# A decoded feed-forward layer behind the attention heads, its weights decoded inside the heads' slots

## The chip, the core and the metric

One core of a Trainium2 chip runs the kernel. TensorE does the matrix products, VectorE, ScalarE and GpSimd (POOL in the profile) the elementwise work, and SyncE (SP) issues most of the DMAs. Each engine works through its own program strictly in order, and semaphores tie the programs together. The metric is the time of one execution in microseconds (us).

## What is computed

Two transformer layers on x of 2 x 1024 rows and 256 columns. Cut to what matters:

```python
x1 = attention(norm(x))            # 16 heads of 128, rotary, causal mask, sign(s) * exp(|s| - max|s|)
W_g, W_u, W_d = lut[gate_idx], lut[up_idx], lut[down_idx]   # 16 values, indices of 4 bits
y = (silu(n @ W_g.T) * (n @ W_u.T)) @ W_d.T                 # 256 -> 688 -> 256
h = x + x1 + b_O + y
# then a second layer: gated linear attention and a ternary feed-forward layer
```

Here n is the normalised x, which the attention and the feed-forward layer of the first block both read. Both add to the same sum (`acc`), so neither needs the other's result. Every float32 operand of most products is split into a high and a low part (`_hi`, `_lo`), and a product is made of three matmuls: hi*hi, hi*lo, lo*hi (`split_products`, lines 73 to 80).

## The kernel before

The kernel runs three blocks one after the other, each ended by a barrier of all engines: `front_block` (line 83), `heads_block` (line 431), `back_block` (line 1041).

**Front.** x comes in four groups of 512 rows (line 173), while ScalarE's queue loads the whole index table `idx`, 4288 columns of int32 (line 183): 1376 for gate, 1376 for up, 1536 for down. VectorE makes the statistics of all four groups, then scales all four (line 318). TensorE transposes them (line 382), ScalarE and VectorE split them into `xt_hi` and `xt_lo` (lines 193, 347). Then twelve pieces of 344 or 384 columns are decoded: VectorE takes the four bits of the index out (`bits`, line 292), ScalarE and GpSimd make eight candidates lut[2j] + bit0 * (lut[2j+1] - lut[2j]) (lines 207, 248), VectorE picks among them by bits 1 to 3 with seven copy_predicated (line 362), ScalarE and GpSimd split the result into `w_hi` and `w_lo` (lines 231, 271). The layer's four groups follow, the first of them between the pieces: gate and up (six steps of twelve matmuls), Silu (line 218), the product (line 329), its split (lines 220, 255), the down products (lines 400 to 402), and the addition to `acc` (line 337). GpSimd also adds the bias b_O to `acc` (line 266).

**Heads.** A unit is one head of one batch; there are 32, and each has a slot, `slot(u)`, written out by hand for every engine. Within a slot the engines work on three units at once: projections and rotation of the next unit (first argument 1), scores, signs, masks and exps of the present one (0), the value and output products of the one before (-1). The order on each engine is fixed by its last lines: ScalarE 706 to 711, GpSimd 791 to 795, VectorE 911 to 919, TensorE 1022 to 1029. What the steps do:

- `score(0, j)` (TensorE) makes row block j, `sign(0, j)` (ScalarE, line 640) its sign, `mask(0, j)` (GpSimd, line 762) its causal mask, `magnitudes(0, j)` (VectorE, line 824) the magnitudes and their maximum, `negate` the negative maximum, `exp` (line 649) the exponentials, `mult` (GpSimd, line 770) sign times exp, `total` (line 658) the sum, `transposes` (TensorE, line 974) and `weights_t` (VectorE, line 873) the transposed weights.
- `project(1, m)` makes K and Q in two halves each and V, `rotate(1, m)` (VectorE, lines 850, 853), `rotation_sum` (GpSimd, line 777), `qk_upper` (ScalarE, line 670) and `qk_lower` (GpSimd, line 787) rotate and split them; a `rotate` waits for the `qk_lower` two steps before (line 847).
- `value_product(-1, c)`, `z_upper` (ScalarE, line 703), `z_lower` (VectorE, line 892), `output` and `add_out` (VectorE, line 906) finish a unit. `reciprocals` (lines 881, 884) invert the sums.
- Four PSUM banks are shared in turn by the 26 jobs of the list `JOBS` (line 449): job n takes the bank of job n - 4, and TensorE waits until the consumer of that job is done (`take_bank`, line 531). So transposes(0,3), job 14, waits for z_lower(-1,1), which empties job 10; transposes(-1,11), job 6, waits for z_lower(-1,0); the second V projection, job 19, for add_out(-1,0).

SP loads a head's weights a head ahead (lines 563 to 572).

**Back.** The second layer; it reads `acc` and is not touched.

## Time and profile before

| | |
|---|---|
| median of 3 runs | 1390.38 us (1390.24 to 1391.41) |
| the profiled execution | 1392.2 us, its span 1390.3 us |
| TensorE busy, of the span | 1230.5 us (89%) |
| VectorE / GpSimd / ScalarE busy | 1103.6 / 991.3 / 862.2 us |
| mean granted TensorE clock | 0.95 of full |

The span is the time from the first to the last instruction of the profiled execution, and all sums below are made against it. "Busy" is time in which an engine has an instruction in hand. In the timelines of the section with the rows, the number in brackets is how long the engine was idle before the instruction, and who released it. Engines of the rows: PE is TensorE, PEld its weight loads, DVE is VectorE, ACT ScalarE, POOL GpSimd; a q behind the name is the engine's queue of instructions.

### The profile page before, as it was taken

The numbers are of one execution on the slowest core, as the hardware profiler recorded it, in microseconds if no ns is written. First come the engines' busy times: TensorE is split into PE (matmuls) and PEld (weight loads), VectorE is DVE, ScalarE is ACT, GpSimd is POOL, SyncE is SP. The second block draws the span as 40 slices with busy tenths as digits, with TensorE's granted clock in tenths as the row PEclk, the third lists the DMA queues.
The fourth block names the chain that finished last, engine by engine and source line by source line (L and its number), as shares of the span: only waits on it lengthen the run. The fifth ranks groups of instructions, "written<-read, shape, count | busy, mean of one in ns | idle before, by whom it ended". The sixth has DMA issues, their size and how long they took to land. (4 is left out here: it accounts for less than half of the span.)

```text
span 1390.3 us, 21029 instructions
## 1 busy us (share of the span) xinstructions
PE 1230.5 (89%) x6466; PEld 983.0 (71%) x6466; DVE 1103.6 (79%) x2420; ACT 862.2 (62%) x1717; POOL 991.3 (71%) x928
## 2 busy tenths in 40 slices
PE   1257987999999999999999999999999999816798
PEld 1236875788777778877777887777788777515688
DVE  5984125788888888888888888888888887597874
ACT  2663223777767677776767777666777776416633
POOL 2564326888888888888888888888888887360464
PEclk9977998999999999999999999999999999957979
DMA  5000000000000000000000000000000000020001
GB/s 177 0 1 1 0 13 0 16 1 16 1 16 16 2 16 1 16 1 17 16 1 16 2 16 1 16 16 1 16 1 16 1 5 1 0 95 1 0 1 61
DMA packets 11677, 20.74 MB, mean 15 GB/s; under 512 B 1329, under 2 KB 7985, under 8 KB 11569
## 3 DMA queue, kind: packets, MB, share of 16 engines
q1 hardware_dynamic: 10992, 17.14, 3.9%
q10 hardware_dynamic: 576, 2.26, 0.4%
q8 instruction: 55, 0.90, 0.3%
q14 instruction: 54, 0.43, 0.1%
HBM read 17.30 MB, written 2.10 MB: 14 GB/s over the span
## 5 line engine op out<-in xcount | busy, mean ns | idle before, releaser
L770 POOL TENSOR_TENSOR a_g<-a_g,a_e 128x128 f32<-128x128 f32 (+7 forms) x256 | 365.3, 1427 | 52.0 <-ACT a_e L649 50.2
L640 ACT ACTIVATE a_g<-a_scores 128x128 f32<-128x128 f32 (+7 forms) x256 | 166.2, 649 | 174.2 <-PE a_scores L79 123.2
L991 PE MATMUL a_bank<-a_wt,a_v 128*128 128x512 f32 (+3 forms) x768 | 266.2, 490 | 2.3 <-DVE a_wt L873 1.3
L649 ACT ACTIVATE a_e<-a_e,a_nmax 128x128 f32<-128x128 f32 (+7 forms) x256 | 197.1, 770 | 88.0 <-DVE a_nmax L834 88.0
L873 DVE COPY a_wt<-a_bank 128x512 f32<-128x512 f32 (+3 forms) x384 | 209.0, 551 | 21.7 <-PE a_bank L974 18.4
L991 PEld LDWEIGHTS a_bank<-a_wt,a_v 128*128 128x128 f32 x768 | 139.6, 191 | 101.2 <-issue 80.8
L824 DVE CUSTOM_DVE_ANT_0 a_e<-a_scores,a_g 128x128 f32<-128x128 f32 (+7 forms) x256 | 190.0, 751 | 10.9 <-POOL a_g L762 6.4
L853 DVE SCALAR_TENSOR_TENSOR a_rot_b<-a_bank,a_bias,a_sin 64x512 f32<-64x512 f32 x256 | 191.9, 750 | 3.7
L974 PE MATMUL a_bank<-ident,a_g 128*128 128x128 f32 x1152 | 184.9, 274 | 6.9 <-DVE a_z_lo L892 3.3
L777 POOL TENSOR_TENSOR a_rot_a<-a_rot_a,a_rot_b 128x512 f32<-128x512 f32 x128 | 164.8, 1287 | 24.4 <-DVE a_rot_b L853 24.4
L762 POOL TENSOR_TENSOR a_g<-a_g,a_tri 128x128 f32<-128x128 f32 x256 | 117.8, 460 | 84.8 <-ACT a_g L640 83.5
L77 PE MATMUL a_bank<-xt_hi,a_w_hi 128*128 128x512 f32 x384 | 168.0, 437 | 11.3 <-DVE a_rot_b L853 7.7
L658 ACT ACTIVATE a_e<-a_g 128x128 f32<-128x128 f32 (+7 forms) x256 | 172.7, 675 | 1.1 <-POOL a_g L770 1.1
L974 PEld LDWEIGHTS a_bank<-ident,a_g 128*128 128x128 f32 x1152 | 139.9, 140 | 36.9 <-issue 27.3
L787 POOL TENSOR_TENSOR a_qk_lo<-a_rot_a,a_qk_hi 128x512 fp32r<-128x512 f32 x128 | 165.0, 1289 | 0.7 <-ACT a_qk_hi L670 0.7
L79 PE MATMUL a_bank<-xt_hi,a_w_lo 128*128 128x512 f32 x384 | 154.1, 401 | 0.0
L78 PE MATMUL a_bank<-xt_lo,a_w_hi 128*128 128x512 f32 x384 | 153.7, 400 | 0.0
L850 DVE SCALAR_TENSOR_TENSOR a_rot_a<-a_bank,a_bias,a_cos 128x512 f32<-128x512 f32 x128 | 95.7, 748 | 59.0 <-POOL a_qk_lo L787 42.3
L77 PE MATMUL a_scores<-a_qk_hi 128*128 128x512 f32 (+3 forms) x384 | 138.4, 360 | 1.9 <-DVE a_top L824 1.5
L79 PE MATMUL a_scores<-a_qk_hi,a_qk_lo 128*128 128x512 f32 (+3 forms) x384 | 133.2, 347 | 0.0
L78 PE MATMUL a_scores<-a_qk_lo,a_qk_hi 128*128 128x512 f32 (+3 forms) x384 | 132.8, 346 | 0.0
L906 DVE SCALAR_TENSOR_TENSOR acc<-a_bank,a_rec,acc 128x256 f32<-128x256 f32 x256 | 111.8, 479 | 20.1 <-PE a_bank L1019 19.3
(209 smaller groups left out, 2572.4 us busy)
## 6 DMA issues: line engine op xcount, KB each, us to landing
a_raw<-in_w_qkv SPq DMA_DIRECT2D x16, 385.5 KB, 3.0
acc<-in_x SPq DMA_DIRECT2D x4, 512.0 KB, 12.0
a_raw_o<-in_w_o SPq DMA_DIRECT2D x16, 128.0 KB, 2.9
out<-acc SPq DMA_DIRECT2D x4, 512.0 KB, 2.9
f_idx<-in_idx ACTq DMA_DIRECT2D x2, 688.0 KB, 6.8
f_idx<-in_idx ACTq DMA_DIRECT2D x1, 768.0 KB, 9.8
b_w_in<-in_w_in SPq DMA_DIRECT2D x1, 768.0 KB, 6.9
b_w_raw<-in_w_fc SPq DMA_DIRECT2D x1, 640.0 KB, 3.9
```

The source lines that it names most:

```text
L77: pe.matmul(out, whi, xhi, start=(i == 0), stop=False, **flags)
L78: pe.matmul(out, whi, xlo, start=False, stop=False, **flags)
L79: last = pe.matmul(out, wlo, xhi, start=False, stop=(i == n - 1), **flags)
L640: act.activation(g[:, j % 4, 0:(j + 1) * P], scores[j % 2][:, 0:(j + 1) * P], ACT.Sign).then_inc(sign_done, 1)
L649: act.activation(r, r, ACT.Exp, bias=nmax[:, w.batch, t:t + 1], scale=1.0).then_inc(exp_done, 1)
L658: act.activation(e[:, t % 4, 0:(t + 1) * P], g[:, t % 4, 0:(t + 1) * P], ACT.Abs, accum_out=den[:, w.batch, t:t + 1]).then_inc(sum_done, 1)
L770: pool.tensor_tensor(a, a, e[:, t % 4, 0:(t + 1) * P], ALU.mult).then_inc(mult_done, 1)
L824: dve.tensor_tensor_reduce(e[:, j % 4, 0:(j + 1) * P], scores[j % 2][:, 0:(j + 1) * P], g[:, j % 4, 0:(j + 1) * P], SCALE, 0.0, ALU.mult, ...
L853: last = dve.scalar_tensor_tensor(out=rot_b[b:b + 64, m % 2, :], in0=ps[a:a + 64, :], scalar=bias[a:a + 64, mat:mat + 1], in1=sin[a:a + 64 ...
L873: dve.tensor_copy(wt[half][:, a:b, col:col + P], src).then_inc(wt_done, 1)
L974: last = pe.transpose(bank[:, (k - a) * P:(k - a + 1) * P], g[:, t % 4, k * P:(k + 1) * P], ident[:, :])
L991: last = pe.matmul(bank[:, a:CH], v[:, w.batch, k, :], wt[c][:, k, a:CH], start=(k == 0), stop=(k == 4 * c + 3))
```

## The change

`front_block` is split. `norm_block` keeps the norm, with each group scaled before the next one's statistics, and loads no indices. The first head's data are requested at once behind x. `heads_block` decodes the weights: `idx` is cut into 29 pieces of 148 columns (the last has 144). In slot n SP loads piece n + 1 and stores piece n - 2; VectorE makes the bits of piece n behind z_lower(-1,1) and ScalarE its eight candidates, in four pairs between sign(0,7) and qk_upper(1,3); in slot n + 1 VectorE selects by three copy_predicated of 592, 296 and 148 elements a row, ScalarE makes the high part and GpSimd the low part, and in slot n + 2 both are stored to `w_scr` in device memory. GpSimd makes no candidates any more. At the start of the last slot with a unit (slot 31) GpSimd issues four loads that bring gate and up back into on-chip memory (`w_gate` over the decoder's buffers, `region_a` over batch 0's q and k). `ffn_block` then computes the layer behind the heads, for all four groups in one go, and loads the down weights at its start. Otherwise the layer's loops are the same. The queries and keys of the two batches are two tensors now instead of one.

```diff
-def front_block(nc, x, idx, lut, b_o, ident_d, acc, xt_hi, xt_lo, ident, load_first_head):
+WG = KT * INTER
+WCOLS = 2 * WG + IT * D
+PIECE = 148
+PIECES = [(a, min(PIECE, WCOLS - a)) for a in range(0, WCOLS, PIECE)]
+NCAND = LUT // 2
+def norm_block(nc, x, lut, b_o, ident_d, acc, xt_hi, xt_lo, ident, lut_sb, dlut, load_first_head):
...
-            sp.dma_start(lut_sb[:, :], lut[0, :].partition_broadcast(P)).then_inc(lut_in, 16)
             x_v = x.rearrange("(g t p) d -> g p t d", p=P, t=TG)
             for g in range(G):
                 sp.dma_start(acc[:, g * TG:(g + 1) * TG, :], x_v[g]).then_inc(x_in[g], 16)
+            sp.dma_start(lut_sb[:, :], lut[0, :].partition_broadcast(P)).then_inc(lut_in, 16)
             sp.dma_start(bo[:, :], b_o[0, :].partition_broadcast(P)).then_inc(bo_in, 16)
-
-            sp.wait_ge(xn_done, G)
             load_first_head(sp)
...
-            for i, (a, b) in enumerate(((0, WG), (WG, 2 * WG), (2 * WG, WCOLS))):
-                act.dma_start(idx_sb[:, a:b], idx[:, a:b]).then_inc(idx_in[i], 16)
...
+            for g in range(3):
+                roots(g)
+            upper(0)
+            roots(3)
+            for g in range(1, G):
+                upper(g)
...
+            for g in range(G):
+                pool.wait_ge(xn_done, g + 1)
+                t = acc[:, g * TG:(g + 1) * TG, :]
+                pool.tensor_tensor(t, t, bo[:, :].unsqueeze(1).to_broadcast([P, TG, D]),
+                                   ALU.add).then_inc(bo_done, 1)
...
+            statistics(0)
+            for g in range(G):
+                normalise(g)
+                if g + 1 < G:
+                    statistics(g + 1)
+                if g:
+                    lower(g - 1)
+            lower(G - 1)
...
+def ffn_block(nc, w_scr, acc, xt_hi, xt_lo, w_gate, w_up, w_gu_in, gu_in_need):
...
+            for n, t in enumerate((wd_hi, wd_lo)):
+                pool.dma_start(t[:, :, :].rearrange("p a b -> p (a b)"),
+                               w_scr[n, :, 2 * WG:WCOLS]).then_inc(wd_in, 16)
...
+            pe.wait_ge(w_gu_in, gu_in_need)
...
 def heads_block(nc, w_qkv, w_o, acc, xt_hi, xt_lo, ident, raw, raw_o, tri, cos, sin,
-                raw_in, raw_o_in, tri_in, tables_in):
+                raw_in, raw_o_in, tri_in, tables_in, idx, lut_sb, dlut, w_scr, region_a, region_b, w_gate, w_gu_in):
...
+        qk1 = sb("a_qk1", [P, 4 * S], F32R)
+        qk = [t[:, 0:4 * S].rearrange("p (part m s) -> p part m s", part=2, m=2) for t in (region_a, qk1)]
+        qk_hi, qk_lo = [t[:, 0, :, :] for t in qk], [t[:, 1, :, :] for t in qk]
+        idx_p = region_b[:, 0:PIECE].bitcast(I32)
+        bit = region_b[:, PIECE:5 * PIECE].bitcast(I32).rearrange("p (b n) -> p b n", b=4)
+        cand = region_b[:, 5 * PIECE:13 * PIECE].rearrange("p (j n) -> p j n", j=NCAND)
+        dec_hi = region_b[:, 13 * PIECE:14 * PIECE].bitcast(F32R)
+        dec_lo = region_b[:, 14 * PIECE:15 * PIECE].bitcast(F32R)
...
+                n = 2 * u.h + u.o
+                if 0 <= n - 2 < NP:
+                    store_piece(n - 2)
+                if 0 <= n + 1 < NP:
+                    load_piece(n + 1)
+            def load_piece(m):
+                off, cols = PIECES[m]
+                wait(sp, bits_done, 2 * m)
+                sp.dma_start(idx_p[:, 0:cols], idx[:, off:off + cols]).then_inc(idx_in, 16)
+            def store_piece(m):
+                off, cols = PIECES[m]
+                sp.wait_ge(dhi_done, m + 1)
+                sp.dma_start(w_scr[0, :, off:off + cols], dec_hi[:, 0:cols].bitcast(F32)).then_inc(dec_out, 16)
+                sp.wait_ge(dlo_done, m + 1)
+                sp.dma_start(w_scr[1, :, off:off + cols], dec_lo[:, 0:cols].bitcast(F32)).then_inc(dec_out, 16)
...
+                def candidates(j0, j1):
+                    m = 2 * u.h + u.o
+                    if not 0 <= m < NP:
+                        return
+                    cols = PIECES[m][1]
+                    act.wait_ge(bits_done, 2 * m + 1)
+                    wait(act, dhi_done, m)
+                    wait(act, dlo_done, m)
+                    for j in range(j0, j1):
+                        act.activation(cand[:, j, 0:cols], bit[:, 0, 0:cols], ACT.Identity,
+                                       bias=lut_sb[:, 2 * j:2 * j + 1],
+                                       scale=dlut[:, j:j + 1]).then_inc(cand_done, 1)
+                def decoded_hi():
+                    m = 2 * u.h + u.o - 1
+                    if not 0 <= m < NP:
+                        return
+                    cols = PIECES[m][1]
+                    act.wait_ge(sel_done, 3 * m + 3)
+                    wait(act, dec_out, 32 * m)
+                    act.activation(dec_hi[:, 0:cols], cand[:, 0, 0:cols], ACT.Copy).then_inc(dhi_done, 1)
                 total(-1, 6); weights_o_hi(-2); sign(0, 1); total(-1, 7); z_upper(-1, 0); exp(0, 0)
                 sign(0, 2); qk_upper(1, 0); sign(0, 3); exp(0, 1); total(0, 0); sign(0, 4)
-                exp(0, 2); qk_upper(1, 1); exp(0, 3); total(0, 1); sign(0, 5); total(0, 2); exp(0, 4)
+                exp(0, 2); qk_upper(1, 1); decoded_hi(); exp(0, 3); total(0, 1); sign(0, 5); total(0, 2); exp(0, 4)
                 z_upper(-1, 1); sign(0, 6); exp(0, 5); total(0, 3); weights_qk_hi(1); values_t(1, 0)
-                sign(0, 7); exp(0, 6); values(1, 0); qk_upper(1, 2); values_t(1, 1); total(0, 4)
-                sign(1, 0); weights_v_hi(1); values(1, 1); exp(0, 7); total(0, 5); qk_upper(1, 3)
+                sign(0, 7); candidates(0, 2); exp(0, 6); values(1, 0); qk_upper(1, 2); candidates(2, 4)
+                values_t(1, 1); total(0, 4); candidates(4, 6)
+                sign(1, 0); weights_v_hi(1); values(1, 1); exp(0, 7); total(0, 5); candidates(6, 8); qk_upper(1, 3)
...
+                def decoded_lo():
+                    m = 2 * u.h + u.o - 1
+                    if not 0 <= m < NP:
+                        return
+                    cols = PIECES[m][1]
+                    pool.wait_ge(dhi_done, m + 1)
+                    pool.tensor_tensor(dec_lo[:, 0:cols], cand[:, 0, 0:cols], dec_hi[:, 0:cols].bitcast(F32),
+                                       ALU.subtract).then_inc(dlo_done, 1)
+                def load_gate_up(region, off):
+                    for i in range(2):
+                        pool.dma_start(region[:, i * WG:(i + 1) * WG],
+                                       w_scr[i, :, off:off + WG]).then_inc(w_gu_in, 16)
+                if 2 * u.h + u.o == 2 * H - 1:
+                    pool.wait_ge(dec_out, 32 * NP)
+                    load_gate_up(w_gate, 0)
+                    pool.wait_ge(scores_done, (u + -1).count(8, 8))
+                    load_gate_up(region_a, WG)
                 mask(0, 1); weights_o_lo(-2); rotation_sum(1, 0); mask(0, 2); weights_v_lo(0)
                 mult(0, 0); qk_lower(1, 0); mask(0, 3); mult(0, 1); rotation_sum(1, 1); mask(0, 4)
-                rotation_sum(1, 2); qk_lower(1, 1); mult(0, 2); mask(0, 5); mult(0, 3); mult(0, 4)
+                rotation_sum(1, 2); qk_lower(1, 1); decoded_lo(); mult(0, 2); mask(0, 5); mult(0, 3); mult(0, 4)
                 mask(0, 6); mult(0, 5); weights_qk_lo(1); mask(0, 7); rotation_sum(1, 3); mult(0, 6)
                 mask(1, 0); qk_lower(1, 2); mult(0, 7); qk_lower(1, 3)
...
+                def bits():
+                    m = 2 * u.h + u.o
+                    if not 0 <= m < NP:
+                        return
+                    cols = PIECES[m][1]
+                    dve.wait_ge(idx_in, 16 * m + 16)
+                    wait(dve, cand_done, NCAND * m)
+                    wait(dve, sel_done, 3 * m)
+                    for b in range(4):
+                        last = dve.tensor_scalar(bit[:, b, 0:cols], idx_p[:, 0:cols], 1 << b, None,
+                                                 ALU.bitwise_and)
+                        if b in (0, 3):
+                            last.then_inc(bits_done, 1)
+                def select(b):
+                    m = 2 * u.h + u.o - 1
+                    if not 0 <= m < NP:
+                        return
+                    cols = PIECES[m][1]
+                    step = 1 << (b - 1)
+                    dve.wait_ge(bits_done, 2 * m + 2)
+                    dve.wait_ge(cand_done, NCAND * (m + 1))
+                    if b > 1:
+                        dve.wait_ge(sel_done, 3 * m + b - 1)
+                    pairs = cand[:, :, 0:cols].rearrange("p (k two s) n -> p k two s n", two=2, s=step)[:, :, :, 0, :]
+                    k = NCAND // (2 * step)
+                    dve.copy_predicated(pairs[:, :, 0, :], bit[:, b, 0:cols].unsqueeze(1).to_broadcast([P, k, cols]),
+                                        pairs[:, :, 1, :]).then_inc(sel_done, 1)
                 weights_t(-1, 7); magnitudes(0, 0); rotate(1, K0); negate(0, 0); weights_t(-1, 8)
                 z_lower(-1, 0); weights_t(-1, 9); magnitudes(0, 1); rotate(1, Q0); negate(0, 1)
-                reciprocals(-1, 1); magnitudes(0, 2); weights_t(-1, 10); weights_t(-1, 11)
-                negate(0, 2); rotate(1, K1); magnitudes(0, 3); magnitudes(0, 4); negate(0, 3)
+                select(1); reciprocals(-1, 1); magnitudes(0, 2); weights_t(-1, 10); weights_t(-1, 11)
+                negate(0, 2); select(2); rotate(1, K1); magnitudes(0, 3); select(3); magnitudes(0, 4); negate(0, 3)
                 rotate(1, Q1); weights_t(0, 0); negate(0, 4)
-                magnitudes(0, 5); weights_t(0, 1); negate(0, 5); z_lower(-1, 1); weights_t(0, 2)
+                magnitudes(0, 5); weights_t(0, 1); negate(0, 5); z_lower(-1, 1); bits(); weights_t(0, 2)
                 weights_t(0, 3); magnitudes(0, 6); add_out(-1, 0); negate(0, 6); reciprocals(0, 0)
                 add_out(-1, 1); weights_t(0, 4); magnitudes(0, 7); weights_t(0, 5); add_out(-1, 2)
...
+        w_scr = nc.dram_tensor("w_scr", [2, P, WCOLS], F32, kind="Internal").ap()
+        with ExitStack() as ffn_ahead:
+            region_a = ffn_ahead.enter_context(nc.sbuf_tensor("region_a", [P, 4 * S], F32R))
+            with nc.sbuf_tensor("w_gate", [P, 2 * WG], F32R) as w_gate:
+                pass
+            region_b = ffn_ahead.enter_context(nc.sbuf_tensor("region_b", [P, 2 * WG], F32))
+            w_gu_in = ffn_ahead.enter_context(nc.semaphore("w_gu_in"))
...
+                norm_block(nc, x, lut, b_o, ident_d, acc, xt_hi, xt_lo, ident, lut_sb, dlut, load_first_head)
+                heads_block(nc, w_qkv, w_o, acc, xt_hi, xt_lo, ident, raw, raw_o, tri, cos, sin,
+                            raw_in, raw_o_in, tri_in, tables_in, idx, lut_sb, dlut, w_scr,
+                            region_a, region_b, w_gate, w_gu_in)
+            ffn_block(nc, w_scr, acc, xt_hi, xt_lo, w_gate, region_a, w_gu_in, 64)
```

## Rows read from the trace of the kernel before

**Rows 1.** Windows, heads stage: length, then busy us (count) by engine, granted clock, DMA

```profile
203.00:1216.60 1013.60, 989.80 (x5248) 778.78 (x5248) 862.36 (x1984) 706.09 (x1409) 834.19 (x816) 0.99 0.03 9
```

**Rows 2.** Timeline, the front: start us, length us, engine, line, what, [idle before]

```profile
1.19 4.82 SPq L173 DMA_DIRECT2D acc<-in_x  x4
...
10.21 1.40 DVE L303 BATCH_NORM_STATS2 f_stats<-acc 128x6 f32<-128x256 f32 x4 [6.30 <-DMA acc<-in_x]
...
25.02 2.06 DVE L292 TENSOR_SCALAR f_bit<-f_idx 128x344 int32<-128x344 int32 x8
29.46 1.29 DVE L347 TENSOR_TENSOR xt_lo<-f_gate,xt_hi 128x512 fp32r<-128x512 f32 x2 [2.38 <-ACT xt_hi L193]
...
203.03 0.63 ACT L595 ACTIVATE a_w_hi<-a_raw 128x512 fp32r<-128x512 f32 x1 [8.80 <-PEq L90]
```

**Rows 3.** Windows, one slot of the heads

```profile
592.70:623.00 30.30, 30.30 (x167) 24.20 (x166) 26.97 (x63) 22.31 (x46) 26.00 (x26) 1.00 0.01 2
```

**Rows 4.** ScalarE: two rows of the timeline; the group of one line, 240 to 1170

```profile
615.08 1.03 ACT L640 ACTIVATE a_g<-a_scores 128x1024 f32<-128x1024 f32 x1 [0.40 <-PE a_scores L79]
...
625.85 0.59 ACT L703 ACTIVATE a_z_hi<-a_bank 128x512 fp32r<-128x512 f32 x1
...
L692 ACT ACTIVATE a_v<-a_bank 128x512 f32<-128x512 f32 x62 | 36.8, 594 | 12.2 <-PE a_bank L1003 12.2
```

**Rows 5.** Timeline of VectorE in the same slot and the next

```profile
596.53 0.55 DVE L873 COPY a_wt<-a_bank 128x384 f32<-128x384 f32 x1
...
606.98 0.75 DVE L850 SCALAR_TENSOR_TENSOR a_rot_a<-a_bank,a_bias,a_cos 128x512 f32<-128x512 f32 x1 [1.18 <-POOL a_qk_lo L787]
...
611.15 0.69 DVE L892 TENSOR_TENSOR a_z_lo<-a_bank,a_z_hi 128x512 fp32r<-128x512 f32 x1
...
626.47 0.69 DVE L892 TENSOR_TENSOR a_z_lo<-a_bank,a_z_hi 128x512 fp32r<-128x512 f32 x1 [0.53 <-ACT a_z_hi L703]
```

**Rows 6.** Timeline of TensorE in the same slot

```profile
597.08 1.03 PE L974 MATMUL a_bank<-ident,a_g 128*128 128x128 f32 x8
...
612.34 0.60 PE L974 MATMUL a_bank<-ident,a_g 128*128 128x128 f32 x4
```

**Rows 7.** Timeline of VectorE: the layer's additions to acc

```profile
176.15 1.22 DVE L337 TENSOR_TENSOR acc<-acc,f_down 128x1024 f32<-128x1024 f32 x1 [7.93 <-PE f_down L402]
...
201.50 1.22 DVE L337 TENSOR_TENSOR acc<-acc,f_down 128x1024 f32<-128x1024 f32 x1 [7.93 <-PE f_down L402]
```

**Rows 8.** Timeline of TensorE early in the back

```profile
1272.42 0.63 PE L79 MATMUL b_kvb<-b_w_in_hi,b_yt_lo 128*128 128x512 f32 x1
...
1275.91 0.39 PE L79 MATMUL b_kvb<-b_w_in_hi,b_yt_lo 128*128 128x512 f32 x1
```

**Rows 9.** Timeline of ScalarE: candidates, and copies of 512 and 256 columns

```profile
61.38 2.92 ACT L207 ACTIVATE f_cand<-f_bit,f_lut,f_dlut 128x344 f32<-128x344 int32 x5
...
613.48 0.62 ACT L595 ACTIVATE a_w_hi<-a_raw 128x512 fp32r<-128x512 f32 x1
...
624.24 0.40 ACT L605 ACTIVATE a_wo_hi<-a_raw_o 128x256 fp32r<-128x256 f32 x1
```

**Rows 10.** Timeline, VectorE and GpSimd while the front decodes

```profile
34.73 3.98 DVE L292 TENSOR_SCALAR f_bit<-f_idx 128x344 int32<-128x344 int32 x4
...
40.26 1.38 DVE L362 COPY_PREDICATED f_cand<-f_bit,f_cand 128x344 f32<-128x344 int32 x3
...
75.92 1.64 DVE L362 COPY_PREDICATED f_chosen<-f_bit,f_cand 128x344 f32<-128x344 int32 x1
...
35.20 0.91 POOL L271 TENSOR_TENSOR f_w_lo<-f_chosen,f_w_hi 128x344 fp32r<-128x344 f32 x1 [2.52 <-ACT f_w_hi L231]
36.07 2.44 POOL L266 TENSOR_TENSOR acc<-acc,f_bo 128x1024 f32<-128x1024 f32 x1
...
75.75 1.39 POOL L255 TENSOR_TENSOR f_ht_lo<-f_h,f_ht_hi 114x512 fp32r<-114x512 f32 x1 [2.39 <-ACT f_ht_hi L220]
```

**Rows 11.** One line's instructions: shortest/median/longest ns, first and last start

```profile
L881 DVE TENSOR_SCALAR a_den_eps<-a_den x64: 157/301/759, 250.2 to 1202.7; 128x4 f32<-128x4 f32 x64
```

More of the change, by code:

```diff
@@ new lines, in norm_block @@
+        x_in = [sem(f"n_x_in{g}") for g in range(G)]
+        ident_in = sem("n_ident_in")
+        bo_in = sem("n_bo_in")
+        lut_in = sem("n_lut_in")
+        stats_done = sem("n_stats_done")
+        var_done = sem("n_var_done")
+        std_done = sem("n_std_done")
+        rstd_done = sem("n_rstd_done")
+        xn_done = sem("n_xn_done")
+        xt_tr = sem("n_xt_tr")
+        xt_hi_done = sem("n_xt_hi_done")
+        xt_lo_done = sem("n_xt_lo_done")
+        bo_done = sem("n_bo_done")
@@ L240, in _ @@
+            roots(3)
+            for g in range(1, G):
+                upper(g)
         @block.gpsimd
         def _(pool):
-            def candidates(m):
-                cols = PIECES[m][1]
-                pool.wait_ge(bits_done, 4 * m + 1)
-                if m >= 2:
-                    pool.wait_ge(sel_done, 7 * (m - 1))
-                for j in range(ACT_CANDS, LUT // 2):
-                    pool.tensor_scalar(candidate(m, j, cols), bit[:, m % 2, 0, 0:cols], dlut[:, j:j + 1],
-                                       lut_sb[:, 2 * j:2 * j + 1], ALU.mult, ALU.add).then_inc(pcand_done, 1)
```

359 lines of the change are left out of this document (135 added, 224 removed).

## The prediction

> **What bounds the kernel now.** I read the busy shares by stage first. The heads stage runs from 203.0 to 1216.6 us with TensorE busy for 989.8 of 1013.6 us [rows 1]; the stage before it, the front, ends where ScalarE starts on the first head's weights at 203.03 [rows 2]. So three stages stand in a row: 203.0 us of front, 1013.6 of heads, 173.7 of back (1390.3 less 1216.6). Then one slot of the heads, 592.7 to 623.0: it lasts 30.30 us, TensorE is busy for all of it at the full granted clock, VectorE for 26.97, GpSimd for 26.00 and ScalarE for 22.31 [rows 3]. By these sums a slot has room: 3.3 us on VectorE, 4.3 on GpSimd, 8.0 on ScalarE. The order of time inside the slot tells more, since every engine takes its work strictly in order.
>
> **The loop hidden behind TensorE.** ScalarE starts sign(0,7) at 615.08 and reaches z_upper(-1,0) of the next slot at 625.85; in those 10.8 us its only wait is for TensorE ahead of values, 12.2 us in 30.5 slots, so 0.40 a slot [rows 4]. Its 8 us of idle time lie in the other half of the slot. VectorE waits 0.53 us for that z_upper, then runs z_lower(-1,0) at 626.47. In the slot before, from the end of z_lower(-1,0), where weights_t starts at 596.53, it has only one real wait, 1.18 us for qk_lower(1,1) of GpSimd at 606.98, before z_lower(-1,1) at 611.15 [rows 5]. This is done at 611.84 and frees the bank in which TensorE starts transposes(0,3) at 612.34 [rows 6]; behind these on TensorE stands score(0,7), and its end releases sign(0,7). That closes a loop of one slot through ScalarE (second half), VectorE (first half) and TensorE. Its whole slack is about 0.5 us at the bank and 0.4 in ScalarE's run. The kernel is bound by TensorE, but this loop is nearly as long.
>
> **Front and norm.** The decode and the first pass of the layer leave the front, and norm_block remains. Before, x lands at 10.21 and the last group is normalised at 25.02, where the first bits start: 14.8 us [rows 2]. Now idx (2.1 MB of the traffic) doesn't compete, so I put the first x at 6 us (bounds 4 and 10). VectorE's three xt_lo groups now stand between the norms (3 x 1.29 us by the pair at 29.46), and three scales wait some 0.4 us each for a bias addition of GpSimd: 6 + 14.8 + 3.9 + 1.2 = 25.9. The last group's transposes, copies and subtractions, some 3.3 us, and the block's end bring the first head to 29.5 (26 to 34) instead of 203.03: **-173.5 us**.
>
> **The layer behind the heads.** Its cadence is that of the additions to acc, 25.35 us a group (176.15 to 201.50) [rows 7]. TensorE feeds them without a break, so four groups are 101.4, plus 0.3 for the entry, 1.5 for the last addition and its hand-over, and 2 for a slow TensorE clock after the thin end of the heads (0 to 4; after such a pause in the back a 512-column matmul takes 0.63 us at 1.2 GHz, 0.39 at 2.4 [rows 8]): **+105.2 us**. The back is unchanged. The Silu table load stands in ScalarE's wait for the first gate, and wd arrives while gate and up run, which take 16.7 us (25.35 less the down products' 8.6).
>
> **Loads and stores.** SP gets 29 index loads and 58 stores, each for buffers used a slot later: free, with a slot of 30 us as cover. If a store came late, decoded_hi would wait with exp(0,3), four totals and the rest of ScalarE queued behind. The four loads of w_gate and region_a are issued on GpSimd at the head of slot 31, ahead of mask(0,1). No DMA issued by GpSimd is in this trace; 0 to 1.2 us each by the issues on SP (four in 4.82 us [rows 2]), I take **+2 us**. Sum without the slots: 1390.3 - 173.5 + 105.2 + 2 = **1324.0**. So the change pays as long as each of its 29 pieces costs a slot less than 66.3 / 29 = **2.3 us**.
>
> **What a piece costs a slot.** *ScalarE.* Five candidates of 344 columns take 2.92 us, a start every 0.57. A copy of 256 columns takes 0.40 us and one of 512 0.62, so 0.86 ns a column [rows 9]; 196 columns fewer leave 0.40 us. Eight are 3.2 us, and all eight stand between sign(0,7) and qk_upper(1,3), thus inside the run without idle time. Its wait gives back 0.4: +2.8 until z_upper(-1,0). decoded_hi (0.3) falls in the half with room.
> *VectorE, select.* Three copy_predicated of 344 columns take 1.38 us from 40.26, a start every 0.43 [rows 10]; at an estimated 1 ns a column that is 0.68, 0.38 and 0.23 us for 592, 296 and 148 elements. select(1) and select(2) come ahead of rotate(1,K1) and delay it by 1.06 plus about 0.35 of waiting for a GpSimd operation in hand. select(3) comes after it, beside rotation_sum(1,2) and qk_lower(1,1), for which VectorE waits 1.18 us anyway: free. That is +1.4, of which the bank takes 0.5: +0.9.
> *VectorE, bits.* Four tensor_scalar, eight of which take 2.06 us at 344 columns [rows 2], so 0.15 us each at 148, if nothing stops them. But at 34.73 four of them take 3.98 us: GpSimd runs 0.91 us from 35.20 and 2.44 from 36.07, and the third and the fourth end only with these. The copy_predicated of 75.92 takes 1.64 instead of 0.5, beside GpSimd's 1.39 us from 75.75 [rows 10]. The small tensor_scalar that each slot has twice shows the same inside the heads: 157 ns at best, 301 median, 759 at most [rows 11]. So an operation of either kind waits until GpSimd's present one ends, and lets the next one in. GpSimd is busy for 86% of a slot, with operations up to 2.4 us. bits() comes behind z_lower(-1,1), when mult(0,4), mask(0,6) and mult(0,5) run almost without gaps. Behind it wait weights_t(0,2), magnitudes(0,6) and negate(0,6), and for this exp(0,6) on ScalarE, inside the run again. With 1.4 us for bits the maximum arrives just as ScalarE has done candidates(0,2); each further operation of 1.3 to 1.85 us that gets in ahead of the fourth (or third) bit comes on top. I count one such in every other slot, at 1.2 us since ScalarE's wait covers a part: +0.6 (0 to 2.6).
> *GpSimd.* decoded_lo is 0.5 us, between qk_lower(1,1) and mult(0,2), in its idle time.
> Together 2.8 + 0.9 + 0.6 = **4.3 us a slot**, 29 times: **+124.7 us**. TensorE's part is then stalls at tr(-1,11), score(0,4), transposes(0,3) and the bank of V1. 1324.0 + 124.7 = 1448.7, in the terms of the profiled span of 1390.3; the median of the runs is 1390.38, so I carry it over: **1449 us**.
>
> The Trainium skill, page "SBUF — State Buffer", section "Who interferes with whom", says that VectorE's 2-port modes (tensor_scalar among them), and VectorE instructions with two SBUF inputs against a GpSimd one that reads SBUF, take a shared pair of ports as an exclusive lock held for the whole instruction. By that rule, the trace agrees: 3.98 us for four bits, 1.64 for one copy_predicated. It speaks against this change, which puts seven such instructions a slot beside GpSimd's fullest stretches; its full price is rival C.
>
> **Rivals.** *A, the queues absorb it (faster).* If only sums counted, VectorE's 26.97 + 1.3 + 0.6 + 1.5 of waits = 30.4 fits the slot, and with 1 us for uneven fitting the time is 1324 + 29 = **1353**. For it: the idle sums, and that magnitudes, masks and exps have slack of their own. Against it: ScalarE's run without idle time.
> *B, ScalarE's delay alone, about no change.* VectorE catches up, and only the bank of tr(-1,11) counts. The eight transposes starting at 597.08 [rows 6] have their second half some 0.9 us after z_lower(-1,0) was done at 596.6. Then 3.2 - 0.4 - 0.8 = 2.0 us a slot: 1324 + 58 = **1382**. It is also the floor if ScalarE's sum is right; it turns to a loss from 2.3 us.
> *C, the port decides.* If each of the four bits waits for a whole GpSimd operation (mean 26.00 us / 26 = 1.0) and the third select isn't free, 2.0 us more a slot: 6.3 x 29 = 183, **1507**.
> *D, a late landing*: the new DMAs don't make their slots, or the last-slot loads hold the layer up. No number of this trace speaks for more than 10 us; it is inside the range.
>
> **Chances.** Forecast (1415 to 1485) 0.52, A 0.14, B 0.12 (half of it faster), C 0.18, the rest 0.04. A measurement of this kernel tells about 0.2%, 2.8 us. Faster 0.20, same 0.03, slower 0.77. Range: cases B and C wholly, A at its slow end: 1368 to 1510.
>
> **What would show it.** Right: the norm block ends near 29 us; the layer behind the heads takes 104 to 107; slots 1 to 28 last 34 to 35 us and the last ones 30; ScalarE has no idle time from sign(0,7) to z_upper, VectorE waits for z_upper by 1 us or more, TensorE's idle time names a_z_lo, a_wt, acc or a_top, and L292's successor has a median far above 0.15 us. Wrong: a slot of 31 to 32 us with TensorE still at 30.3 busy of it (A); or candidates whose starts are 0.3 us apart instead of 0.40, which alone takes 23 us off the forecast.

## The result and the profile after

The changed kernel takes **1447.4 us**, the kernel before 1390.3 us beside it: 1.041 times as long (95% interval 1.038 to 1.044), slower by 4.1%. This is the median of three executions (1444.1, 1447.4 and 1451.5 us); a fourth, slow one took 3402.6 us and is left out, and with it the median of four would read 1449.4 us. The forecast was 1449 us, and it expected a loss. Its total came out within 2 us, less than the 7 us over which the three spread; the shares that it gave to the three kinds of decoding instruction did not, as the experiments show.

Windows of the changed kernel by stage (columns as in [rows 1]); the profiled execution took 1451.45 us, its span 1449.5 us:

```profile
0.00:31.00 31.00, 7.85 (x32) 6.28 (x32) 21.98 (x65) 6.21 (x13) 9.61 (x8) 1.00 0.37 127
31.00:1172.70 1141.70, 1038.69 (x5248) 778.04 (x5248) 979.29 (x2187) 796.44 (x1670) 855.59 (x849) 0.99 0.06 16
1172.70:1277.40 104.70, 103.10 (x576) 86.67 (x576) 21.48 (x29) 30.23 (x49) 32.08 (x26) 0.98 0.05 16
1277.40:1449.50 172.10, 116.48 (x610) 100.57 (x610) 129.51 (x211) 72.41 (x162) 73.25 (x44) 0.76 0.09 32
```

The front is 172 us shorter, the layer stands behind the heads with 104.7 us, and the heads, with the same 5248 matmuls as in [rows 1], take 1141.7 instead of 1013.6 us: 128.1 us more. VectorE has 203 instructions more there and GpSimd 33. One slot, from one z_upper(-1,0) to the next:

```profile
580.20:614.90 34.70, 31.56 (x162) 23.48 (x161) 31.16 (x69) 24.57 (x54) 26.39 (x28) 1.00 0.10 28
```

34.70 us against 30.30 in [rows 3], and TensorE idles for 3.1 of them at the full clock. Taken by the starts of sign(0,7) between 165 and 1000 us, the mean slot is 34.87 us, before it is 30.47. Slots of two kinds alternate, for in every other one ScalarE also splits the next head's weights: 30.30 and 30.70 us before. What ended the waits (200 to 1080 us; engine, tile and line <- releaser: us in total, times, longest):

```profile
PE a_bank L1008 <- DVE a_z_lo L895: 22.9, 50, 1.0
PE a_bank L1051 <- DVE a_wt L876: 14.7, 22, 0.7
PE a_bank L77 <- DVE acc L909: 12.5, 22, 0.6
PE a_scores L77 <- DVE a_top L827: 10.6, 26, 0.4
...
DVE a_z_lo L895 <- ACT a_z_hi L661: 42.0, 25, 2.0
...
ACT a_e L607 <- DVE a_nmax L837: 56.1, 73, 1.2
```

Nearly all of TensorE's waits name a result of VectorE. VectorE waits for z_upper (a_z_hi) up to 2.0 us at a time where [rows 5] had 0.53. The timeline of ScalarE and VectorE in this slot, the rows of the decoding and what stands next to them:

```profile
601.00 1.02 ACT L598 ACTIVATE a_g<-a_scores 128x1024 f32<-128x1024 f32 x1 [0.81 <-PE a_scores L79]
601.92 0.90 ACT L674 ACTIVATE region_b<-region_b,a_lut,a_dlut 128x148 f32<-128x148 int32 x2
603.98 1.05 ACT L607 ACTIVATE a_e<-a_e,a_nmax 128x896 f32<-128x896 f32 x1 [1.16 <-DVE a_nmax L837]
...
614.89 0.59 ACT L661 ACTIVATE a_z_hi<-a_bank 128x512 fp32r<-128x512 f32 x1
...
584.66 0.83 DVE L942 COPY_PREDICATED region_b<-region_b 128x592 f32<-128x592 int32 x1
...
587.78 0.48 DVE L942 COPY_PREDICATED region_b<-region_b 128x296 f32<-128x296 int32 x1
...
591.07 0.89 DVE L942 COPY_PREDICATED region_b<-region_b 128x148 f32<-128x148 int32 x1
...
598.01 3.01 DVE L924 TENSOR_SCALAR region_b<-region_b 128x148 int32<-128x148 int32 x4
...
615.52 0.69 DVE L895 TENSOR_TENSOR a_z_lo<-a_bank,a_z_hi 128x512 fp32r<-128x512 f32 x1 [1.32 <-ACT a_z_hi L661]
```

Two candidates in 0.90 us are starts 0.40 apart, as estimated. From sign(0,7) to z_upper(-1,0) ScalarE needs 13.89 us here and 14.59 in a slot in which it splits weights; before, these were 10.53 and 10.77 ([rows 4] shows one with weights). It has one gap of 1.16 us: exp(0,6) waits for a maximum that stands on VectorE behind the masks. These four masks take 3.01 us here and 1.32 us one slot on, at 632.65. The fourth mask alone makes the difference. Here and there it starts 1.09 us after the first, 0.03 us after a GpSimd multiplication has started, and it either ends only with that multiplication or gets through ahead of it:

```profile
599.08 1.86 POOL L753 TENSOR_TENSOR a_g<-a_g,a_e 128x768 f32<-128x768 f32 x1
599.11 1.92 DVE L924 TENSOR_SCALAR region_b<-region_b 128x148 int32<-128x148 int32 x1
...
633.72 1.97 POOL L753 TENSOR_TENSOR a_g<-a_g,a_e 128x768 f32<-128x768 f32 x1
633.74 0.22 DVE L924 TENSOR_SCALAR region_b<-region_b 128x148 int32<-128x148 int32 x1
```

### The profile page after: what moved, and what is told of

Same layout as the page of the kernel before. It is cut to its first block and busy times, and to the rows that moved or that the text cites. A ratio compares the mean times of both kernels' runs of the same rounds, so it can differ in the third digit from the quotient of the medians.

```text
span 1449.5 us, 21492 instructions
## 1 busy us (share of the span) xinstructions
PE 1266.1 (87%) x6466; PEld 971.6 (67%) x6466; DVE 1152.3 (79%) x2491; ACT 905.3 (62%) x1894; POOL 970.5 (67%) x927
## 5 line engine op out<-in xcount | busy, mean ns | idle before, releaser
L745 POOL TENSOR_TENSOR a_g<-a_g,a_tri 128x128 f32<-128x128 f32 x256 | 121.0, 473 | 169.0 <-ACT a_g L598 167.0
L1008 PE MATMUL a_bank<-ident,a_g 128*128 128x128 f32 x1152 | 191.7, 276 | 34.1 <-DVE a_z_lo L895 29.5
L876 DVE COPY a_wt<-a_bank 128x512 f32<-128x512 f32 (+3 forms) x384 | 205.9, 549 | 4.9 <-PE a_bank L1008 2.8
L616 ACT ACTIVATE a_e<-a_g 128x128 f32<-128x128 f32 (+7 forms) x256 | 173.5, 678 | 1.1 <-POOL a_g L753 1.1
L77 PEld LDWEIGHTS a_bank<-xt_hi,a_w_hi 128*128 128x128 f32 x384 | 73.4, 191 | 66.1 <-issue 51.5
L674 ACT ACTIVATE region_b<-region_b,a_lut,a_dlut 128x148 f32<-128x148 int32 (+1 forms) x232 | 105.1, 504 | 0.0
L895 DVE TENSOR_TENSOR a_z_lo<-a_bank,a_z_hi 128x512 fp32r<-128x512 f32 x64 | 44.2, 691 | 66.8 <-ACT a_z_hi L661 63.5
L1051 PE MATMUL a_bank<-a_wo_hi,a_z_hi 128*128 128x256 f32 x256 | 81.7, 319 | 17.1 <-DVE a_wt L876 16.3
```

What stands on the lines that cost most here:

```text
L77: pe.matmul(out, whi, xhi, start=(i == 0), stop=False, **flags)
L616: act.activation(e[:, t % 4, 0:(t + 1) * P], g[:, t % 4, 0:(t + 1) * P], ACT.Abs, accum_out=den[:, w.batch, t:t + 1]).then_inc(sum_done, 1)
L876: dve.tensor_copy(wt[half][:, a:b, col:col + P], src).then_inc(wt_done, 1)
L1008: last = pe.transpose(bank[:, (k - a) * P:(k - a + 1) * P], g[:, t % 4, k * P:(k + 1) * P], ident[:, :])
```

## The experiments

Every run keeps the moved layer, the norm block, the copy of the upper half, the lower half and all loads and stores. "Per piece" is a difference of times over 29. The runs of no_candidates spread over 14 us (1387.7 to 1401.8), those of the changed kernel over 7, those of the others over 5.3 at most, and the kernel before gave 1390.1 to 1391.8 us beside them; so a few us, or 0.1 to 0.2 us per piece, tell nothing.

### Leave out one row, or all three

```diff
 # no_candidates, ScalarE: candidates()
-if not 0 <= m < NP:
+if m != 0:
     return
 # no_bits, VectorE: bits()
-if not 0 <= m < NP:
+if m != 0:
     return
 # no_selects, VectorE: select(b)
+return
 # no_decode: all three edits
```

The waits on what is left out are adapted to match.

> ScalarE makes the eight candidates of piece 0 only; bits, selects, the copy of the upper half and the loads and stores stay in all 29 slots, so the other pieces are decoded from wrong candidates. The prediction's theory (VectorE waits for a z_upper that comes after ScalarE's row of eight): 2.8 us of the 4.3 us per slot go, slots of 34.95 - 2.8 = 32.1 us, 29 x 2.8 = 81 us in all, so 1449 - 81 = 1368 us (1360 to 1378). Rival, the port decides (the bits' waits for GpSimd and the blocked selects carry the loss): under 20 us go, so 1430 us or more.

> VectorE makes the four bit masks of piece 0 only; candidates, selects, copies, loads and stores stay in all 29 slots, so every piece is decoded from the first one's bits. The prediction's theory: the bits are worth 0.6 us per slot, 17 us in all, so 1432 us (1415 to 1440, since the row of four lasted 3.01 us in one slot and 1.32 us in the next). Rival, the port decides: their 1.3 to 3.0 us on VectorE come back whole, 2.2 us x 29 = 63 us, so 1386 us.

> VectorE does none of the three selects; candidates, bits, copies, loads and stores stay in all 29 slots, so each piece is left as its first candidate. The prediction's theory: 0.9 us per slot go, 26 us in all, so 1423 us (1408 to 1430). If the whole time of the three on VectorE (0.83 + 0.48 + 0.89 = 2.2 us) were on the path, 1386 us; if they lie in slack, 1445 us or more.

> Candidates and bits of piece 0 only and no selects at all; the two copies that split a piece and its load and store stay in all 29 slots. The prediction's theory: the slots go back to 30.5 us and the time to its base of 1324 us without the decoding (1318 to 1332). Rival, something else of the move slows the slots (the new buffers, the loads and stores, the copies): slots over 31 us and 1340 us or more.

Measured: no_decode 1328.8 us, no_candidates 1396.8, no_bits 1422.1, no_selects 1387.5. The **base is right**: 1328.8 against 1324, slots of 30.51 us in the mean, and one slot looks like [rows 3]:

```profile
610.17:640.47 30.30, 30.30 (x166) 24.23 (x165) 27.00 (x63) 22.63 (x48) 26.49 (x27) 1.00 0.01 2
```

So the copies, the lower halves, the loads and stores and the new buffers cost the slots nothing, and the decoding costs 1447.4 - 1328.8 = 118.6 us, 4.1 per piece (4.3 forecast). But the **split is wrong**. Without the candidates 51 us go, 1.7 per piece and not 2.8, between the two numbers expected; without the selects 60 us, 2.1 per piece and not 0.9, as if their whole 2.2 us were on the path; without the masks 25 us, 0.9 and not 0.6, inside the expected range. The three savings add up to 136 us, more than there is to save, so each row must also be measured alone.

### One row alone

```diff
 # only_candidates: bits() for piece 0 alone, select() returns
 # only_selects:    candidates() and bits() for piece 0 alone
 # only_bits:       candidates() for piece 0 alone, select() returns
```

> The eight candidates of every piece stay on ScalarE, with the copies, loads and stores; the four bit masks are made for piece 0 alone and no select is done, so VectorE has nothing of the decoding and the pieces are left as candidates. Theory 1 (the prediction's: ScalarE's row of eight delays z_upper, and VectorE and TensorE wait for it): 2.8 us per slot over the 1328.8 us without decoding, so 1410 us. Theory 2 (VectorE is full: slots grow by what VectorE gets beyond the some 3.6 us per slot that it has spare; its own decoding work took that spare time away): the candidates' delay is mostly absorbed, slots of 30.5 to 31.5 us, 1330 to 1358 us.

> The three selects of every piece stay on VectorE, with the copies, loads and stores; candidates and bits are made for piece 0 alone. Theory 1 (each term by itself): 0.9 us per slot over 1328.8, so 1355 us. Theory 2 (VectorE is full only when all three come together): 2.2 us of the 3.6 us spare are used, slots stay within 0.4 us of 30.5, so 1329 to 1342 us.

> The four bit masks of every piece stay, with the copies, loads and stores; candidates are made for piece 0 alone and no select is done. Of the three rows of the decoding the masks are the one that has not been alone yet. With the candidates present they added nothing (1387.5 against 1387.0 us), with the selects present 30 us (1396.8 against 1366.9). If VectorE's row of masks costs only together with the selects, as time that VectorE has to spare without them: 1329 to 1336 us. If the waits at the port cost by themselves (the row takes 3.01 us, 1.7 us more than the 1.32 us of a quiet one): 1.0 us per slot or more, 1358 us or more.

Measured: 1387.0, 1366.9 and 1351.9 us. Neither theory holds for any of the three. All eight combinations, in us over the 1328.8 without decoding:

```
masks              23.1        selects + masks      68.0
selects            38.1        candidates + masks   58.7
candidates         58.2        candidates + selects 93.3
                               all three           118.6
```

Alone they cost 0.8, 1.3 and 2.0 us per piece, and these sum to 119.4 us, as good as the 118.6. Theory 2 (VectorE full, each part free by itself) falls: its slots do not stay at 30.5 us with the selects alone (31.85), although VectorE's sum would fit.

Why they add up shows in TensorE's row. The time from each of its starts to the next, averaged over the slots from 350 to 1000 us and less the same in the run without decoding, grows by 0.1 us or more at these places alone (us a slot):

```
                        masks   selects   candidates   all three
V transposes                                 0.58         0.16
project(1,Q0)                                0.28         0.27
transposes(-1,11)                            0.82         0.83
project(1,Q1)                                0.37         0.38
score(0,4)                       0.58                     0.48
transposes(0,3)                  0.54                     0.39
project(1,V1)            0.40                             0.72
output(-1,2)             0.36                             0.73
the whole slot           0.78    1.32        2.06         4.34
```

Each kind stops TensorE at places of its own. With the candidates alone it waits for z_lower(-1,0) at transposes(-1,11), not for z_lower(-1,1) at transposes(0,3), and for a copy of ScalarE ahead of the V transposes:

```profile
596.68 0.60 PE L1009 MATMUL a_bank<-ident,a_g 128*128 128x128 f32 x4
...
604.70 0.63 PE L1038 MATMUL a_bank<-ident,a_vt 128*128 128x128 f32 x4 [0.42 <-ACT a_vt L640]
...
614.24 0.63 PE L1009 MATMUL a_bank<-ident,a_g 128*128 128x128 f32 x4 [1.03 <-DVE a_z_lo L896]
```

The first line is transposes(0,3), the third transposes(-1,11). The windows from 200 to 1000 us of before, of the run without decoding, of selects alone and of all three say why sums of busy time mislead (VectorE's is the third):

```profile
200.00:1000.00 800.00, 783.59 (x4161) 619.38 (x4160) 688.26 (x1571) 561.12 (x1123) 671.57 (x658) 0.99 0.03 10
```
```profile
200.00:1000.00 800.00, 799.48 (x4313) 634.27 (x4312) 707.35 (x1626) 585.29 (x1179) 693.90 (x693) 1.00 0.06 16
```
```profile
200.00:1000.00 800.00, 776.22 (x4118) 605.48 (x4117) 734.77 (x1634) 560.57 (x1133) 672.48 (x668) 1.00 0.06 16
```
```profile
200.00:1000.00 800.00, 737.68 (x3764) 552.33 (x3763) 710.91 (x1584) 577.74 (x1220) 613.97 (x609) 1.00 0.05 15
```

With the selects alone VectorE is busy for 735 of 800 us, and TensorE has lost 23 us already; with all three VectorE is busy for 711, in fewer and longer slots (29.2 us of 31.85, then 31.0 of 34.87). It is never full: it stands in its order, waiting for others. The order inside the slot decides, as the prediction argued, yet not in ScalarE's loop alone.

The masks show that the cost of a row depends on its neighbours. Their line in the run with masks and candidates (no_selects), with masks alone, and in the changed kernel (count | busy us, mean ns, windows 200 or 300 to 1000 us):

```profile
L923 DVE TENSOR_SCALAR region_b<-region_b 128x148 int32<-128x148 int32 x96 | 31.9, 392 | 0.0
```
```profile
L925 DVE TENSOR_SCALAR region_b<-region_b 128x148 int32<-128x148 int32 x96 | 52.1, 602 | 0.0
```
```profile
L924 DVE TENSOR_SCALAR region_b<-region_b 128x148 int32<-128x148 int32 x80 | 56.9, 770 | 0.0
```

Four at a time they are busy for 1.33 us in the first (31.9 over 24), where they cost nothing over candidates alone (58.7 against 58.2), 2.2 us alone, and 2.8 us in the changed kernel; four times the mean of one is more, since each starts before the last has ended. In the first no multiplication of GpSimd has started when the fourth mask comes, alone one has in every other slot (rows of 3.01 and 1.33 us by turns), and in the changed kernel in all: the slot's rhythm sets which GpSimd operations the row meets.

### The candidates in ScalarE's idle half

```diff
 # ScalarE; m = 2 * u.h + u.o - 1, the piece of the slot before
-sign(0, 2); qk_upper(1, 0); sign(0, 3); exp(0, 1); total(0, 0); sign(0, 4)
+candidates(0, 2); sign(0, 2); qk_upper(1, 0); candidates(2, 6); sign(0, 3); exp(0, 1)
+total(0, 0); candidates(6, 8); sign(0, 4)
...
 # VectorE
-negate(0, 2); select(2); rotate(1, K1); magnitudes(0, 3); select(3); magnitudes(0, 4); negate(0, 3)
-rotate(1, Q1); weights_t(0, 0); negate(0, 4)
+negate(0, 2); rotate(1, K1); magnitudes(0, 3); select(1); magnitudes(0, 4); negate(0, 3)
+select(2); rotate(1, Q1); select(3); weights_t(0, 0); negate(0, 4)
```

> The same decoding at the same place in ScalarE's work but half a slot later: the eight candidates of a piece move from behind sign(0,7) to the next slot, two ahead of sign(0,2), four ahead of sign(0,3), two ahead of sign(0,4), where ScalarE waited 0.72 to 1.95 us each time for TensorE; selects, the copy of the upper half and the lower half follow later in that slot. VectorE's and GpSimd's work is the same. Theory 1: z_upper comes on time again, 2.8 us per slot go, 1368 us (1360 to 1380). Theory 2: VectorE keeps its 4.4 us of bits and selects, which overrun its spare time with its other waits; only its waits for z_upper go (42.0 us over 25 slots, 1.7 us each): 1400 us (1390 to 1412). If ScalarE's waits there were not spare, 1440 or more.

> As the run early, but no select is done, so the pieces are left as candidates; candidates (in the first half of the next slot), masks, copies, loads and stores stay. If VectorE's time is what is left of the loss there (no gap on it, three selects of 3.29 us in a slot of 34.1 us), the slot shortens by the selects until TensorE bounds it again at 30.5 us: 1333 to 1345 us. If moving the candidates had cost by itself, as ScalarE's eight in front of three sign: 1360 us or more.

Measured: early **1428.3** us, only 19 us less than the changed kernel and outside the ranges of both theories; without the selects 1377.9. The first half worked, for TensorE stops no more at transposes(-1,11), the Q projections and the V transposes, and VectorE's waits for z_upper fall from 42.0 to 10.9 us. What took their place, in the run early (waits from 200 to 1080 us, then timelines):

```profile
DVE a_z_lo L896 <- ACT a_z_hi L661: 10.9, 26, 0.6
...
PE a_bank L1052 <- DVE a_wt L877: 23.5, 25, 1.0
PE a_bank L77 <- DVE a_wt L877: 15.5, 26, 0.8
...
609.89 1.38 DVE L943 COPY_PREDICATED region_b<-region_b 128x592 f32<-128x592 int32 x1
...
611.97 0.78 DVE L943 COPY_PREDICATED region_b<-region_b 128x296 f32<-128x296 int32 x1
...
614.94 1.13 DVE L943 COPY_PREDICATED region_b<-region_b 128x148 f32<-128x148 int32 x1
...
618.44 3.29 DVE L925 TENSOR_SCALAR region_b<-region_b 128x148 int32<-128x148 int32 x4
...
610.54 1.85 POOL L771 TENSOR_TENSOR a_qk<-a_rot_a,a_qk 128x512 fp32r<-128x512 f32 x1
```

The three selects now take 3.3 us instead of 2.2, and the masks 3.3 us in every slot behind the first. The first select takes 0.55 us more than in the changed kernel, beside a GpSimd addition in hand until 610.59, and the GpSimd subtraction behind that addition takes 1.85 instead of 1.29 us. VectorE has no gap from z_lower at 600.90 to the end of the stretch that I read (628). So the loop through ScalarE was mended, and VectorE's row in front of weights_t took over. The run without selects stayed at 1377.9 us. That is in the range that was expected if moving the candidates had cost by itself (1360 or more), but TensorE's row says otherwise: the slot is 32.33 us, the masks take 3.30 us in it, behind them TensorE waits 0.91 us for a_wt and 0.57 for acc, and the two places (output(-1,2) and the bank of V1) have 0.94 and 0.81 of the 1.8 us above 30.5. It stops nowhere ahead of sign(0,2) to sign(0,4).

### One instruction for the four masks

```diff
-for b in range(4):
-    last = dve.tensor_scalar(bit[:, b, 0:cols], idx_p[:, 0:cols], 1 << b, None,
-                             ALU.bitwise_and)
-    if b in (0, 3):
-        last.then_inc(bits_done, 1)
+dve.tensor_tensor(bit[:, :, 0:cols], idx_p[:, 0:cols].unsqueeze(1).to_broadcast([P, 4, cols]),
+                  masks[:, :].unsqueeze(2).to_broadcast([P, 4, cols]),
+                  ALU.bitwise_and).then_inc(bits_done, 2)
```

> The four bit masks come from one instruction of 592 elements (indices and a constant row of four masks, both broadcast) in place of four of 148; nothing else differs. If the four cost by their waits for the port that VectorE and GpSimd share, a row that took 3.01 or 1.32 us takes 0.7 to 1.0 us: 0.6 to 1.3 us per slot, 1412 to 1432 us. If a wait falls on the one instead, or the instruction itself is slower, no change: 1445 us or more.

Measured: **1422.4** us, 25 us less, the same as with no masks at all (1422.1). The one instruction takes 1.15 us in each of the 28 slots behind the first; that much finds room, so all that the masks cost in the changed kernel came with the row of four. The edit changes two things, the number of instructions and their form (tensor_scalar to tensor_tensor), and no run takes them apart; the row's length, though, came from the fourth mask's wait, which the one instruction, started 1.4 us ahead of that multiplication, does not have:

```profile
L925 DVE TENSOR_TENSOR region_b<-region_b,a_masks 128x592 int32<-128x592 int32 x21 | 24.1, 1148 | 0.0
```

### Both, and VectorE's part at its waits

```diff
 # spread: both edits above, and on VectorE
-magnitudes(0, 3); select(1); magnitudes(0, 4); negate(0, 3); select(2); rotate(1, Q1); select(3)
+magnitudes(0, 3); magnitudes(0, 4); negate(0, 3); select(1); rotate(1, Q1)
...
-z_lower(-1, 1); bits(); weights_t(0, 2); weights_t(0, 3)
+z_lower(-1, 1); weights_t(0, 2); select(2); weights_t(0, 3)
...
-weights_t(0, 5); add_out(-1, 2); weights_t(0, 6); negate(0, 7); add_out(-1, 3)
+weights_t(0, 5); select(3); add_out(-1, 2); weights_t(0, 6); negate(0, 7); bits(); add_out(-1, 3)
```

The two copies that split a piece move too, to the end of ScalarE's and of GpSimd's slot.

> Both edits together, the complete decoding: candidates ahead of sign(0,2), sign(0,3) and sign(0,4) of the next slot, and one instruction for the four masks. In the run with the early candidates alone VectorE ran without a gap through most of the slot, its four masks took 3.29 us and its three selects 1.38 + 0.78 + 1.13 = 3.29 us. Theory A (the loss is now VectorE's time, and the masks' and selects' time is mostly waiting for GpSimd at the shared port): the one instruction takes 0.8 to 1.2 us, 2.1 to 2.5 us per slot go until another engine bounds the slot, 29 x 1.8 = 52 us: 1376 us (1362 to 1390). Theory B (the two edits mend the same delay): 1421 us, as the better one alone.

> As early_one_bits, with VectorE's four instructions of the decoding moved to where it waited in the run without decoding: the first select ahead of the rotation of Q1 (idle 1.18 us), the second ahead of weights_t(0,3) (0.68 us), the third and the masks ahead of the last two add_out (0.43 and 0.41 us); the copies of the halves move behind. Theory A: 0.5 to 0.9 us per slot more go: 1350 to 1365 us. If the waits at the port decide and not the places, the same as early_one_bits within 5 us.

Measured: early_one_bits **1377.2** us, 0.990 times the kernel before (0.988 to 0.993), and spread **1360.2** us, 0.978 times it (0.977 to 0.980). Both came out as their theory A had it. Both compute the whole of it, and both beat both kernels. The one mask instruction, worth 25 us before, is worth 51 us where VectorE's row is what is late (1428.3 to 1377.2). Spreading the rest takes 17 us more with the same instructions. In spread:

```profile
606.65 1.28 POOL L773 TENSOR_TENSOR region_a<-a_rot_a,region_a 128x512 fp32r<-128x512 f32 x1
...
606.80 1.82 DVE L943 COPY_PREDICATED region_b<-region_b 128x592 f32<-128x592 int32 x1
...
200.00:1000.00 800.00, 786.18 (x4135) 607.41 (x4134) 773.97 (x1664) 641.63 (x1335) 688.52 (x669) 1.00 0.06 16
```

The first select now takes 1.82 us instead of 0.83, the worst of all runs, yet most of it is free. The rotation of Q1 behind it starts at 608.51, 0.58 us after GpSimd's subtraction has ended (607.93), for which it waited before. VectorE is busy, port waits included, for 774 of 800 us, and the mean slot is 31.77 us. Of TensorE's stops in the changed kernel 0.25 us a slot is left at transposes(0,3) and 0.13 at project(1,Q1), and 0.66 have come at transposes(0,7) and at the next slot's project(1,K0). What holds it there, and with it the 31 us that remain over the run without decoding, I did not take apart.

## Why the prediction was right, point by point

**Front and norm**: right. First head at 31.00 us, forecast 29.5; -172.0 instead of -173.5. x came at 5.23 us (6 assumed). One wait at the port was larger than the 0.4 us taken: where VectorE adds the epsilon to the second group's variances, beside GpSimd's bias addition,

```profile
10.78 2.34 POOL L165 TENSOR_TENSOR acc<-acc,n_bo 128x1024 f32<-128x1024 f32 x1 [10.33 <-DMA n_bo<-in_b_o]
10.88 2.27 DVE L181 TENSOR_SCALAR n_veps<-n_mv 128x4 f32<-128x4 f32 x1
```

**The layer behind the heads**: right, 104.7 us against 105.2. The additions to acc come every 25.32 us (four, three steps in 75.97):

```profile
1200.19 1.22 DVE L310 TENSOR_TENSOR acc<-acc,f_down 128x1024 f32<-128x1024 f32 x1 [7.89 <-PE f_down L331]
...
1276.16 1.22 DVE L310 TENSOR_TENSOR acc<-acc,f_down 128x1024 f32<-128x1024 f32 x1 [7.89 <-PE f_down L331]
```

**Loads and stores**: right. The slots do not feel those of SP. The four issues of GpSimd take 2.3 us, 2 forecast:

```profile
1128.04 1.26 POOL L786 DMA_DIRECT2D w_gate<-w_scr  x2
1129.28 1.08 POOL L786 DMA_DIRECT2D region_a<-w_scr  x2
```

**Base and break-even**: 1328.8 measured, 1324 estimated; the 4.8 us between them I did not take apart. The true break-even is (1390.3 - 1328.8) / 29 = 2.1 us per piece, 2.3 forecast.

**Per piece, 4.3 us**: the total is right (4.1), its terms are not. The steps can be held against the runs in the order in which the prediction added them. *Candidates*, 2.8 us, measured 58.2 / 29 = 2.0: too large. *Selects on top of them*, 0.9 us, measured 35.1 / 29 = 1.2: too small. *Masks on top of both*, 0.6 us, measured 25.3 / 29 = 0.9: too small. The errors have opposite signs and cancel; that the total hit within 2 us is chance.

The term that was most mis-sized is ScalarE's +2.8. Its instructions were sized rightly (0.40 us a start), but with the candidates alone ScalarE needs 12.98 us in the mean from sign(0,7) to z_upper(-1,0), 2.36 more than before (10.62), since small gaps besides the 0.4 us of waiting are given back. Its way was wrong too. The prediction sent this delay through VectorE's row to z_lower(-1,1) and the bank of transposes(0,3). In the run with the candidates alone that place shows no delay at all: VectorE makes it up in its own waits, and TensorE stops at transposes(-1,11), at the two Q projections and at the V transposes instead.

The selects were underpriced: 1.3 alone, 1.2 on top of the candidates, 2.1 last in, where +0.9 was the forecast. Beside the candidates the first two take 0.83 + 0.48 = 1.31 us, near the 1.06 + 0.35 estimated; the prediction took the bank's 0.5 off the whole of it. But score(0,4) waits for magnitudes(0,2), which stands right behind select(1), and nothing was taken for that: beside the candidates the selects hold score(0,4) up by 0.57 us and transposes(0,3) by another 0.40. The bank's slack, too, is 0.5 us in every other slot alone and 0.2 in the rest (from the end of z_lower(-1,1) to transposes(0,3), run without decoding). Alone, the first two selects take 1.17 and 0.73 us in the mean:

```profile
L944 DVE COPY_PREDICATED region_b<-region_b 128x592 f32<-128x592 int32 x21 | 24.6, 1170 | 0.0
L944 DVE COPY_PREDICATED region_b<-region_b 128x148 f32<-128x148 int32 x21 | 18.7, 888 | 0.0
L944 DVE COPY_PREDICATED region_b<-region_b 128x296 f32<-128x296 int32 x21 | 15.3, 727 | 0.0
```

Whether select(3) is free, as the prediction had it, was not tried: it takes 0.89 us instead of an estimated 0.23, and in the changed kernel decoded_hi waits 2.1 us for it.

The masks: "one GpSimd operation more in every other slot" ahead of the fourth was the assumption; that is what happens, but in 24 of the 28 rows behind the first, which take 3.0 us (four take 1.3). The prediction named the way of this delay rightly: exp(0,6) waits 1.16 us for its maximum. Of TensorE's stops it named transposes(-1,11), score(0,4), transposes(0,3) and the bank of V1, and all four are there; output(-1,2), the Q projections and the V transposes it did not name.

**Rivals.** A (the queues absorb it, 1353) and B (1382) are out as totals for this order of work. A fails in each single row already. But A's number came near once the work stood at the waits: 1360 us. B is right for the candidates by themselves: it had VectorE catch up and only the bank of transposes(-1,11) count, at 2.0 us a slot or 58 us, and 58.2 was measured; that bank has 0.82 of it, though, so the size is in part luck. C (the port decides, 1507) is out as a size, since one mask of the four waited for a GpSimd operation of 1.86 us, and not all four. As a share it is real: 25 of the 118.6 us. D did not appear.

**The port.** The Trainium skill, page "SBUF — State Buffer", section "Who interferes with whom", has VectorE and GpSimd exclude each other at the shared pair of ports for a whole instruction. The runs agree where they show it: 2.27 us for an addition of 128x4 beside a GpSimd addition of 2.34, and 1.92 us for the fourth mask beside a multiplication of 1.86. What four instructions against one showed fits it: a row of four small ones can be held up at each, and one of four times the elements was not.

## What to carry to other kernels

Work fits into idle time only where the engine waits for others in its order; eight instructions of 0.40 us in the half without waits cost 2 us a slot, although 8 us stood idle in the other half. Move such work to the rows with waits on every engine that has a share of it, and re-read the trace after each step, for mending one engine's order (19 us) only brings out the next engine's. And take a part out alone, then put it in alone: the savings summed to 136 us of 119 here, so one series by itself would have told the wrong shares.

## What the runs showed of the hardware

Four VectorE instructions of 148 columns took from 1.32 to 3.30 us in all by what GpSimd did beside them; one instruction of four times the elements took 0.82 to 1.15 us behind the first slot. In the changed kernel the whole difference is one wait: a mask that started 0.03 us after a GpSimd multiplication took 1.92 us in 24 slots (started 0.025 to 0.036 us after the multiplication) and 0.22 in four (0.017 to 0.026 us after it). A small predicated copy behaves in the same way (0.83, 1.38 and 1.82 us for the same 592 elements in three orders of work), and the GpSimd operation beside it can take longer (1.29 to 1.85 us). I had counted such a wait in every other slot; how often it comes is set by where the row falls against GpSimd's, and leaving out unrelated work shifts that: masks that cost 23 us by themselves cost nothing that can be measured (0.5 us) beside the candidates.
